# One core, token tower: last group routed in two halves, first group added by tiles, weights of the second expert early

## The chip, the core and the metric

The kernel runs on 1 core of one Trainium2 chip. The metric is the device time of one execution in microseconds (us); the median of three runs is given, and one execution was profiled. Engines are named as in the profile: PE is TensorE, PEld its weight load, DVE is VectorE, ACT is ScalarE, POOL is GpSimd, SP is SyncE, which here only issues DMAs.

## The reference

4 x 1024 token ids become rows of 256 features. `h` is the embedding row plus a positional table. Then two residual blocks follow, each on the layer-normed `h`:

```python
h = emb_table[x] + pe
h = h + attn(_layernorm(h))      # retention with 16 heads, then a gated ffn of 682 hidden features
h = h + ffn(_layernorm(h))       # mixture of experts
```

The mixture of experts sends each of the 4096 tokens to the best 2 of 32 experts (softmax over 32 logits, the two weights normed to sum 1). An expert takes at most C = 308 tokens, in the order of the tokens; what comes later is dropped. Each expert computes `gelu(xe @ w1 + b1) @ w2 + b2` with 256 to 1024 to 256 features, and the weighted rows are added to their tokens:

```python
pos_all = jnp.cumsum(oh, axis=0) - 1          # place of a token in its expert, by counting
he = jax.nn.gelu(jnp.einsum('ecd,edf->ecf', xe, w1) + b1[:, None, :], approximate=False)
ye = jnp.einsum('ecf,efd->ecd', he, w2) + b2[:, None, :]
```

## The kernel before, in words

**Groups.** The 4096 tokens are worked in G = 8 groups of 512 (4 tiles of 128 rows). `steps` runs step 0 to step 8 by hand: step s does the first block's retention of group s ("first") beside the ffn of group s - 1 ("second"), with the head of group s + 1 ("ahead": gather of the embedding rows, table, two norms, transposes `xT`, `queries`). Step 0 has no ffn yet, step 8 (s == G) has only the ffn of the last group and its routing. Each engine has its own program (SP from L321, POOL L395, ACT L545, DVE L774, PE L1175), with the order of the work written out by hand in `step`, and semaphores between them.

**Precision.** Most products are taken three times: a matrix is split into a high part (ACT casts it to float32r) and a low part (DVE subtracts the high part), and high x high, high x low and low x high are summed (`split_product` L1200, `product` L1508). All products issue from one line, L1181.

**Start.** SP loads indices, the table `pe_tab`, constants; POOL gathers four tiles (`gather` L396). When all four have landed, SP loads the weights (L330 to L332) and POOL adds the table to all four tiles (`head`, L411). DVE takes their statistics (`head_stats`), POOL two roots (`head_roots`), DVE norms (`head_norm`), ACT makes `an` (`normed`, L551), behind its casts of the weights Wq, Wk, Wg (L567 to L571). PE transposes `an`, ACT takes it twice (`xT`, L558), DVE makes `xnl` (L828), and PE starts `queries` (L1226).

**Retention.** A step takes four chunks of 128 tokens: `score` (L1273) into four banks, `mask` on DVE (L899, tile `sm`), then `chunk` (L1304) with the masked product, the state and `kv`. GpSimd takes the roots of the head-wise norm (`grst`, L480). `keep_busy(b, n)` (L1192) issues n matmuls of a constant into a free bank; each shows as two matmul records, and their results are not used.

**Ffn.** `glu(j)` on PE makes two halves of one hidden tile, ACT the silu `su` (`u`, L584), DVE the gate and the split; `ffn_out(0)` and `ffn_out(1)` (L1407) sum into banks 4 and 5. `ffn_out(0)` waits for all silus (L1411). DVE adds and norms half by half (`ffn_sum` L1025, `next_rows` L1013) into `pl`, the rows that go to the experts.

**Routing.** PE transposes `pl` (L1470), ACT copies it, PE makes logits, ACT and PE transpose them back, DVE finds the two best experts (L1087 to L1110), POOL takes a power for the weights (`ed`, L501), PE counts by products with triangles of ones (`count`, L1208), DVE sets the slots (`place_rows`, L852), and POOL scatters the rows to `xe` in memory with eight indirect DMAs, one for each tile and choice (`scatter`, L447).

**Experts.** `experts` (L189) runs 32 parts in order. PE: `first_layer(e, m)` for eight hidden tiles, six products each, and between them `second_layer(e - 1, m - 1)`, six products each. ACT applies gelu (L755), DVE casts and subtracts (`heh` L1159, `hel` L1161). Within expert e, W2 of e is split at m = 1, 2 (half of the low part on POOL, `w2_low` L505) and W1 of e + 1 at m = 4, 5; the rows of e + 1 are transposed at m = 5 (`to_features` L1488), and `xe_low` follows at m = 6. SP loads W1 and W2 of e + 1 when those of e have been split (L377 to L388). An expert's output is taken by DVE (`take_y` L1143, tile `yT`), transposed (`to_tokens` L1497), weighted by ACT (`weighted` L738, tile `yw`) and added to the result in memory by three indirect DMAs on POOL (`scatter_add` L517), which wait until those of the expert before have landed. After the last expert's part come its `second_layer` and the outputs of experts 30 and 31.

## Time and profile before

| | before |
|---|---|
| runs, us | 1058.43, 1060.76, 1060.34 (median 1060.34) |
| profiled execution's own time, us | 1060.22 |
| its span, us | 1058.4 |
| mean granted TensorE clock | 0.981 |
| PE, PEld, DVE, ACT, POOL busy | 93%, 83%, 77%, 53%, 55% of the span |

The span goes from the first to the last instruction; the execution's own time has a little more around it. Times in the profile are us from the span's start. A timeline row gives start, duration, engine, line of the kernel, operation, out<-in with partitions x elements, and how many instructions are merged; in brackets stands the idle time before it and what released it. The granted clock is in parts of full speed: 1.00 is 2.4 GHz, 0.50 is 1.2 GHz. GpSimd and SP rows that issue a DMA show the issue, not the transfer.

### The profile page before, as it was taken

The page shows a single profiled execution, that of the slowest core. Times are in us where ns is not written, and L with a number is a line of the kernel's source. Part 1 is how long each engine was busy: PE and PEld are TensorE (multiplying, and loading weights), DVE is VectorE, ACT ScalarE, POOL GpSimd, SP SyncE. Part 2 cuts the span into 40 slices and gives each one's busy share as a digit, 9 for nine tenths or more (in the row PEclk, how much of TensorE's full clock was granted, in tenths as well). Part 3 has the DMA queues.
Part 4 walks back from the last instruction along what each step waited for, and adds up shares of the span by engine and source line. Part 5 has one row for each costly group of instructions (what it writes and reads, how often), then busy time and mean ns, then how long its engine had stood idle before and what let it go on. Part 6 is the DMA issues. An engine that isn't in the chain of part 4 may idle for free.

```text
span 1058.4 us, 24201 instructions
## 1 busy us (share of the span) xinstructions
PE 983.1 (93%) x8854; PEld 879.4 (83%) x8854; DVE 814.5 (77%) x1813; ACT 565.8 (53%) x1023; POOL 582.5 (55%) x439
## 2 busy tenths in 40 slices
PE   1889999999999999998887999999999999999993
PEld 0757887878788888876737999999999999999993
DVE  4666878788787978776527888888888888888981
ACT  3435554545545455543215666666666666666661
POOL 6163567565757667544232366555655557555654
PEclk9899999999999999999997999999999999999997
DMA  8763020111111010003013665666556765566532
GB/s 259 189 162 96 2 81 23 56 46 41 61 41 51 23 54 9 31 7 103 30 50 117 195 190 168 168 200 202 169 180 173 207 190 169 167 198 204 170 96 33
DMA packets 52060, 122.04 MB, mean 115 GB/s; under 512 B 9796, under 2 KB 36222, under 8 KB 43795
## 3 DMA queue, kind: packets, MB, share of 16 engines
q1 hardware_dynamic: 32307, 101.22, 29.8%
q0 software_dynamic: 19680, 19.82, 9.7%
q8 instruction: 50, 0.82, 0.3%
q14 instruction: 23, 0.19, 0.1%
HBM read 90.60 MB, written 33.36 MB: 117 GB/s over the span
## 4 chain that ended last, share of the span: by engine, by line
PE 73%; DVE 8%; POOL 8%; issue 6%; DMA 2%; ACT 2%; POOLq 0%; SPq 0%; ACTq 0%
PE bank L1181 66%; POOL xe L457 3%; DVE sm L904 2%; PE bank L1502 2%; POOL out L523 1%; PE bank L1493 1%; DMA out<-yw,meta 1%; PE bank L1195 1%; POOL hres L411 1%; DVE prodl L896 1%; POOL hf L469 1%; POOL hres L403 1%; DVE small L787 1%; POOL small L480 1%; PE bank L1470 1%
## 5 line engine op out<-in xcount | busy, mean ns | idle before, releaser
L755 ACT ACTIVATE he<-bank,B 128x308 f32<-128x308 f32 x256 | 132.8, 519 | 171.2 <-PE bank L1181 165.5
L509 POOL TENSOR_TENSOR W2l<-W,W2h 128x1024 fp32r<-128x1024 f32 x32 | 100.9, 3152 | 183.8 <-ACT W2h L736 183.8
L1159 DVE CAST heh<-he 128x308 fp32r<-128x308 f32 x256 | 139.8, 546 | 57.6 <-ACT he L755 57.4
L523 POOL DMA_INDIRECT out<-yw,meta x96 | 158.5, 1651 | 34.7 <-issue 30.0
L1181 PE MATMUL bank<-xeh,W1h 128*128 128x308 f32 x512 | 163.9, 320 | 7.1 <-issue 5.9
L1181 PE MATMUL bank<-xel,W1h 128*128 128x308 f32 x512 | 157.4, 307 | 0.0
L1181 PE MATMUL bank<-heh,W2h 128*128 128x308 f32 x512 | 156.7, 306 | 0.7 <-DVE yT L1146 0.7
L1181 PE MATMUL bank<-xeh,W1l 128*128 128x308 f32 x512 | 156.7, 306 | 0.0
L1181 PE MATMUL bank<-hel,W2h 128*128 128x308 f32 x512 | 155.9, 304 | 0.0
L1181 PE MATMUL bank<-heh,W2l 128*128 128x308 f32 x512 | 155.5, 304 | 0.0
L1161 DVE TENSOR_TENSOR hel<-he,heh 128x308 fp32r<-128x308 f32 x256 | 122.8, 480 | 8.8
L480 POOL TENSOR_TENSOR small<-small,half 128x16 f32<-128x16 f32 x32 | 94.1, 2942 | 42.7 <-DVE small L931 42.7
L1181 PEld LDWEIGHTS bank<-xeh,W1h 128*128 128x128 f32 x512 | 98.0, 191 | 8.7 <-issue 7.7
L1181 PEld LDWEIGHTS bank<-xel,W1h 128*128 128x128 f32 x512 | 98.2, 192 | 0.0
L1181 PEld LDWEIGHTS bank<-xeh,W1l 128*128 128x128 f32 x512 | 97.9, 191 | 0.0
L1181 PEld LDWEIGHTS bank<-heh,W2h 128*128 128x128 f32 x512 | 96.4, 188 | 1.6 <-DVE yT L1146 0.9
L904 DVE TENSOR_TENSOR sm<-bank,const 128x512 f32<-128x512 f32 x128 | 79.5, 683 | 22.8 <-PE bank L1181 22.4
L1181 PEld LDWEIGHTS bank<-heh,W2l 128*128 128x128 f32 x512 | 96.6, 189 | 0.0
L1181 PEld LDWEIGHTS bank<-hel,W2h 128*128 128x128 f32 x512 | 96.3, 188 | 0.0
L457 POOL DMA_INDIRECT xe<-pl,slot x64 | 64.0, 999 | 25.6 <-issue 18.6
L1134 DVE TENSOR_TENSOR W1l<-W,W1h 128x1024 fp32r<-128x1024 f32 x64 | 77.9, 1218 | 0.0
L1181 PE MATMUL bank<-x2h,Winh 128*128 128x512 f32 x160 | 66.5, 416 | 0.8 <-issue 0.8
(213 smaller groups left out, 2369.3 us busy)
## 6 DMA issues: line engine op xcount, KB each, us to landing
W<-w SPq DMA_DIRECT2D x64, 1024.0 KB, 5.9
xe<-pl SPq DMA_DIRECT2D x1, 10062.0 KB
xr<-xe SPq DMA_DIRECT2D x32, 314.4 KB
pe_tab<-positions SPq DMA_DIRECT2D x8, 512.0 KB, 4.6
out<-hf SPq DMA_DIRECT2D x8, 512.0 KB, 3.2
out<-yw,meta POOLq DMA_INDIRECT x96, 6.7
Win<-w_in SPq DMA_DIRECT2D x1, 1364.0 KB
xe<-pl,slot POOLq DMA_INDIRECT x64
```

The source lines that it names most:

```text
L403: pool.indirect_dma_start(hres[par][:, j, :], None, emb, bass.IndirectOffsetOnAxis(ap=idxg[:, j:j + 1], axis=0)).then_inc(emb_landed, 16)
L457: pool.indirect_dma_start(xe, bass.IndirectOffsetOnAxis(ap=slot[:, 2 * j + k:2 * j + k + 1], axis=0), pl[:, j, k, :], None, bounds_check=E ...
L480: pool.tensor_tensor(grst[:, H * c:H * (c + 1)], gvar[:, H * c:H * (c + 1)], half[:, 0:H], ALU.pow).then_inc(grst_set, 1)
L509: pool.tensor_tensor(W2l[b][:, t, :], W2[:, t, :], W2h[b][:, t, :].bitcast(f32), ALU.subtract).then_inc(w2l_also, 1)
L523: pool.indirect_dma_start(out, bass.IndirectOffsetOnAxis(ap=meta[b][0:SR[j], j, 0:1].bitcast(i32), axis=0), yw[b][0:SR[j], j, :], None, co ...
L755: act.activation(he[:, m % 2, :], bank[m % 4][:, 0:C], ACT.Gelu, bias=B1_col(e, m)).then_inc(h1_taken, 1)
L904: dve.tensor_tensor(sm[:, q, :, :], bank[q][:, :].rearrange("p (h n) -> p h n", h=4), causal.unsqueeze(1).to_broadcast([P, 4, P]), ALU.mul ...
L1134: dve.tensor_tensor(W1l[b][:, k, :], W1[:, k, :], W1h[b][:, k, :].bitcast(f32), ALU.subtract).then_inc(w1l_set, 1)
L1159: dve.tensor_copy(heh[b][:, m, :], he[:, m % 2, :]).then_inc(heh_set, 1)
L1161: dve.tensor_tensor(hel[b][:, m, :], he[:, m % 2, :], heh[b][:, m, :].bitcast(f32), ALU.subtract).then_inc(hel_set, 1)
L1181: return pe.matmul(o, l, r, start=start, stop=stop, skip_group_check=loose)
L1502: ins = pe.transpose(bank[4 + j // 2][0:SR[j], (j % 2) * D + k * P:(j % 2) * D + (k + 1) * P], yT[:, k, j * SP_:j * SP_ + SR[j]], ident)
```

## The change

- **First group by tiles.** Each of the four gathers of group 0 has its own semaphore (`emb_first`). DVE, not POOL, adds the table, tile by tile, and takes each tile's statistics at once. SP loads the weights when the second tile has landed. `h_set` counts one less from then on.
- **Constants' products placed anew.** ACT loads its table with a silu of one column, makes `an` first, casts Wq alone, then `xT`, then the other weights; DVE likewise splits Wq, then `xnl`, then the rest. In step 0, `keep_busy(5, 2)` stands ahead of the first masked product in place of one behind the next score, and one `keep_busy` ahead of the last `to_tokens`. `keep_busy(0, 17)` behind the routing becomes `keep_busy(4, 14)`, and one stands behind expert 0's transposes.
- **Every step.** `ffn_out(0)` waits for one silu less.
- **Last group in two halves.** In step 8 all engines run `last_routing`: transposes, logits, best two, weights, counts and slots for tiles 0, 1, then 2, 3. Logits are made with tokens on partitions, so the copy and transpose back go. Four scatters follow each half.
- **Second expert's weights early.** W2 of expert 0 and W1 of expert 1 are split ahead of expert 0's first product, W2's low part of expert 0 on DVE alone; SP issues W1 and W2 of expert 1 ahead of the wait for the scatters.
- **Second-last expert's end.** In the last part PE does two `second_layer(30)` per tile for m < 4, then `second_layer(31, m - 4)`; DVE takes y of expert 30 at m = 4, PE transposes it at m = 5, ACT weights it at m = 6.

The diff, cut to its core:

```diff
-            sp.wait_ge(emb_landed, 16 * J)
+            sp.wait_ge(emb_first[1], 16)
             for dst, src in ((Wq, wq), (Wk, wk), (Wg, wg), (Wv, wv), (Wo, wo)):
-                sp.dma_start(dst[:, :, :], src.rearrange("(k p) n -> p k n", p=P)).then_inc(in_w, 16)
-            sp.wait_ge(h_set, 1)
+                sp.dma_start(dst[:, :, :], src.rearrange("(k p) n -> p k n", p=P)).then_inc(in_wq if dst is Wq else in_w, 16)
+            sp.wait_ge(pos_added, J)
...
-            sp.wait_ge(emb_landed, 16 * 2 * J)
+            sp.wait_ge(emb_landed, 16 * J)
...
             steps(sp, step)
+
+            sp.wait_ge(w1l_set, KD)
+            sp.dma_start(W1[:, :, :], w1[1]).then_inc(w1_in, 16)
+            sp.wait_ge(w2l_set, 1)
+            sp.wait_ge(w2l_also, 1)
+            sp.dma_start(W2[:, :, :], w2[1]).then_inc(w2_in, 16)
...
+                wait(sp, xeT_full, KD * e)
                 wait(sp, meta_in_set, e)
                 sp.dma_start(xr[1 - b][:, :, :], xe_e[e + 1]).then_inc(xr_in[1 - b], 16)
+                if first:
+                    return
...
-            scatter(G + 1)
+            for i in range(2):
+                pool.wait_ge(end_dl_set, i + 1)
+                pool.tensor_tensor(ed[:, 2 * i:2 * i + 2], euler[:, 0:2], dl[:, 2 * i:2 * i + 2], ALU.pow).then_inc(end_ed_set, 1)
+            for i in range(2):
+                pool.wait_ge(end_rows_copied, i + 1)
+                pool.wait_ge(end_slot_set, i + 1)
+                pool.wait_ge(end_wt_set, i + 1)
+                for j in (2 * i, 2 * i + 1):
+                    for k in range(2):
+                        pool.indirect_dma_start(
+                            xe, bass.IndirectOffsetOnAxis(ap=slot[:, 2 * j + k:2 * j + k + 1], axis=0),
+                            pl[:, j, k, :], None, bounds_check=E * CP - 1, oob_is_err=False).then_inc(scattered, 16)
...
-            act.wait_ge(in_w, 16 * 5)
-            for high, raw in ((Wqh, Wq), (Wkh, Wk), (Wgh, Wg), (Wvh, Wv)):
+            act.activation(table[:, 0:1], const[:, 0:1], ACT.Silu)
+            normed(0, 0)
+            act.wait_ge(in_wq, 16)
+            act.activation(Wqh[:, :, :], Wq[:, :, :], ACT.Copy).then_inc(w_high, 1)
+            xT(0)
+            act.wait_ge(in_w, 16 * 4)
+            for high, raw in ((Wkh, Wk), (Wgh, Wg), (Wvh, Wv)):
                 if raw is Wv:
-                    normed(0, 0)
                     act.wait_ge(v_centred, 1)
                 act.activation(high[:, :, :], raw[:, :, :], ACT.Copy).then_inc(w_high, 1)
-            xT(0)
...
+                if second and s == G:
+                    act.wait_ge(x2l_set, KD * s)
+                    for i in range(2):
+                        act.wait_ge(end_xT_full, i + 1)
+                        act.activation(xtT[:, :, i * 2 * P:(i + 1) * 2 * P], bank[6 + i][:, :].rearrange("p (k n) -> p k n", k=KD),
+                                       ACT.Copy).then_inc(end_xT_taken, 1)
+                        act.wait_ge(xt_set, 2 * p + i + 1)
+                        act.activation(pl[:, 2 * i:2 * i + 2, 1, 0:D], pl[:, 2 * i:2 * i + 2, 0, 0:D], ACT.Copy).then_inc(end_rows_copied, 1)
...
-                    if m == 1 or m == 2:
+                    if (m == 1 or m == 2) and not first:
                         w2_high(e, b, m - 1)
                     if m == 3 and (not isinstance(e, int) or e > 1):
                         weighted(e - 2, b)
-                    if m in (4, 5) and not last:
+                    if m == 6 and last:
+                        weighted(E - 2, 0)
...
-            head_stats(0, 0, 1)
+            dve.wait_ge(pe_in, 16)
+            for j in range(J):
+                dve.wait_ge(emb_first[j], 16)
+                dve.tensor_tensor(hres[0][:, j, :], hres[0][:, j, :], pe_tab[:, j, :], ALU.add).then_inc(pos_added, 1)
+                dve.wait_ge(pos_added, j + 1)
+                last = dve.bn_stats(st_h[:, j, :], hres[0][:, j, :])
+            last.then_inc(bn, 1)
+            dve.wait_ge(bn, 1)
+            for j in range(J):
+                last = dve.bn_aggr(mv_h[:, j, :], st_h[:, j, :])
+            last.then_inc(stats_h, 1)
             head_norm(0, 0)
...
+            low_part(0, Wql, Wq, Wqh)
...
             xn_low(0)
+            dve.wait_ge(in_w, 16 * 4)
...
+            low_part(1, Wkl, Wk, Wkh)
+            low_part(2, Wgl, Wg, Wgh)
             take_qk(0, 0)
             take_qk(0, 1)
+            low_part(3, Wvl, Wv, Wvh)
...
+                def top(i):
+                    j2 = slice(2 * i, 2 * i + 2)
+                    dve.wait_ge(end_lg_full, i + 1)
+                    mine(dve.tensor_tensor(lgs[:, j2, :], bank[2 + i][:, 0:2 * E].rearrange("p (j e) -> p j e", j=2),
+                                           gb[:, :].unsqueeze(1).to_broadcast([P, 2, E]), ALU.add))
+                    own()
+                    for j in (2 * i, 2 * i + 1):
+                        last = dve.max(m8[:, j, :], lgs[:, j, :])
+                    mine(last)
+                    own()
+                    dve.tensor_tensor(dl[:, j2], m8[:, j2, 1], m8[:, j2, 0], ALU.subtract).then_inc(end_dl_set, 1)
...
+                top(0)
+                chosen(0)
+                weights(0)
+                top(1)
+                place(0)
+                chosen(1)
+                weights(1)
+                place(1)
...
+                if s == G:
+                    ffn_sum(0)
+                    next_rows(0)
+                    ffn_sum(1)
+                    next_rows(1)
+                    last_routing()
+                    return
...
                     for k in range(KD):
                         w1_low(0, 0, k)
+                    for k in range(KD):
+                        w2_low(0, 0, k)
+                    for k in range(KD):
+                        w1_low(1, 1, k)
                     xe_low(0, 0)
                 if not isinstance(e, int) or e > 1:
...
+                    if m == 4 and last:
+                        take_y(E - 2)
+                    if m in (4, 5) and not first and not last:
...
-            take_y(E - 2)
...
+                def features(i):
+                    pe.wait_ge(xt_set, 2 * (G - 1) + i + 1)
+                    for k in range(KD):
+                        for jj in range(2):
+                            last = pe.transpose(bank[6 + i][:, (2 * k + jj) * P:(2 * k + jj + 1) * P],
+                                                pl[:, 2 * i + jj, 0, k * P:(k + 1) * P], ident)
+                    last.then_inc(end_xT_full, 1)
...
+                features(0)
+                token_logits(0)
+                keep_busy(4, 1)
+                features(1)
+                token_logits(1)
+                keep_busy(4, 1)
+                counts(0)
+                keep_busy(4, 2)
+                counts(1)
...
+                    if not second and c == 0:
+                        wait(pe, gate_taken, KD)
+                        keep_busy(5, 2)
...
                 glu(NH - 1)
                 if first:
+                    if not second:
+                        keep_busy(5, 1)
...
-                        wait(pe, u_taken, NH * s)
+                        wait(pe, u_taken, NH * s - 1)
...
-                    keep_busy(0, 3)
+                    last_routing()
+                    return
...
-            count(G + 1)
-            keep_busy(0, 17)
+            keep_busy(4, 14)
...
+                    keep_busy(6, 1)
+                if last:
+                    for m in range(MF):
+                        first_layer(e, b, m)
+                        if m < MF // 2:
+                            second_layer(e - 1, 1 - b, 2 * m)
+                            second_layer(e - 1, 1 - b, 2 * m + 1)
+                        else:
+                            second_layer(e, b, m - MF // 2)
+                        if m == 2:
+                            to_tokens(e - 2)
+                        if m == 5:
+                            wait(pe, yt_taken, SJ * (e - 1))
+                            to_tokens(e - 1)
+                    return
...
-            for m in range(MF):
-                if m == 1:
-                    to_tokens(E - 2)
+            for m in range(MF // 2, MF):
```

## Rows read from the trace of the kernel before

**Rows 1.** Waits of TensorE, whole span: us in total, times, longest.
```profile
PE bank L1181 <- ACT su L590: 4.6, 8, 0.8
```

**Rows 2.** Timeline of the start: start, us, engine, line, idle before and its releaser.
```profile
13.19 1.40 DVE L787 BATCH_NORM_STATS2 small<-hres 128x6 f32<-128x256 f32 x4 [4.69 <-POOL hres L411]
17.43 1.04 POOL L427 TENSOR_TENSOR small<-small,half 128x4 f32<-128x4 f32 x1
19.11 1.69 ACT L555 ACTIVATE an<-a,small 128x256 f32<-128x256 f32 x4
25.72 0.77 PE L1181 MATMUL bank<-xnh,Wqh 128*128 128x512 f32 x1 [2.84 <-DVE xnl L831]
```

**Rows 3.** Timeline of the last routing to expert 0's rows; no weight row.
```profile
528.36 0.73 DVE L1021 TENSOR_SCALAR pl<-hf,small 128x256 f32<-128x256 f32 x2 [0.81 <-POOL small L487]
533.03 0.29 DVE L1089 TENSOR_TENSOR lgs<-bank,gb 128x128 f32<-128x128 f32 x1 [3.94 <-PE bank L1224]
538.27 2.36 DVE L1134 TENSOR_TENSOR W1l<-W,W1h 128x1024 fp32r<-128x1024 f32 x2
536.55 14.84 PE L1195 MATMUL bank<-const 128*128 128x512 f32 x34
539.31 1.10 POOL L457 DMA_INDIRECT xe<-pl,slot  x1 [4.20 <-DVE slot L870]
548.39 0.97 POOL L457 DMA_INDIRECT xe<-pl,slot  x1 [0.30 <-issue]
554.16 0.76 PE L1493 MATMUL bank<-const,xr 104*128 104x104 f32 x6 [2.76 <-DMA xr<-xe]
```

**Rows 4.** Timeline of step 0, TensorE.
```profile
44.30 1.94 PE L1181 MATMUL bank<-sm,vz 128*32 128x128 f32 x32 [2.27 <-DVE sm L904]
46.16 2.09 PE L1181 MATMUL bank<-qT,kX 32*128 32x128 f32 x32
50.95 1.06 PE L1181 MATMUL bank<-sm,vz 128*32 128x128 f32 x32
51.94 1.17 PE L1181 MATMUL bank<-qT,kX 32*128 32x128 f32 x32
71.91 1.09 PE L1445 MATMUL bank<-const,ret 128*128 128x128 f32 x8 [1.41 <-DVE ret L937]
```

**Rows 5.** Busy time by stretch in step 0; PEclk is the granted clock.
```profile
core 0: us, PE busy (x) PEld busy (x) DVE busy (x) ACT busy (x) POOL busy (x), PEclk, DMA share, GB/s
44.00:46.00 2.00, 1.70 (x32) 1.38 (x32) 0.38 (x2) 0.00 (x0) 0.00 (x0) 0.50 0.80 201
```

**Rows 6.** Timeline at the end of step 2's ffn, ScalarE and TensorE.
```profile
182.08 1.69 ACT L555 ACTIVATE an<-a,small 128x256 f32<-128x256 f32 x4
184.14 1.03 PE L1189 MATMUL bank<-const,an 128*128 128x128 f32 x8
```

**Rows 7.** The page's DMA issues: operation xcount, KB each, us to landing.
```profile
W<-w SPq DMA_DIRECT2D x64, 1024.0 KB, 5.9
```

**Rows 8.** Timeline: expert 1's first product, TensorE.
```profile
571.99 0.60 PE L1181 MATMUL bank<-xeh,W1h 128*128 128x308 f32 x1 [5.73 <-issue]
```

**Rows 9.** Chain that ended last, 60 products of one expert: start, us, what.
```profile
985.51 8.56 PE bank L1181 x60
```

**Rows 10.** Timeline of the end, all engines.
```profile
1031.98 0.52 ACT L755 ACTIVATE he<-bank,B 128x308 f32<-128x308 f32 x1 [1.18 <-PE bank L1181]
1033.29 0.98 DVE L1146 TENSOR_SCALAR yT<-bank,B 128x308 f32<-128x308 f32 x2
1034.32 0.41 PE L1181 MATMUL bank<-heh,W2h 128*128 128x308 f32 x1 [0.67 <-DVE yT L1146]
1035.28 0.82 PE L1502 MATMUL bank<-const,yT 128*104 128x128 f32 x6
1038.05 1.62 POOL L523 DMA_INDIRECT out<-yw,meta  x1 [1.61 <-ACT yw L744]
1046.34 1.60 POOL L523 DMA_INDIRECT out<-yw,meta  x1 [2.88 <-DMA out<-yw,meta]
```

More of the change, by code:

```diff
@@ L120, in build @@
         two_ones = sb("two_ones", [P, 1])
+        table = sb("table", [P, 2])
         euler = sb("euler", [P, J])
@@ L226, in build @@
         slots_empty = sem("slots_empty")
+        emb_first = [sem(f"emb_first{j}") for j in range(J)]
+        pos_added, in_wq = sem("pos_added"), sem("in_wq")
         first_idx_in, idx_in, emb_landed = sem("first_idx_in"), sem("idx_in"), sem("emb_landed")
@@ L497, in step @@
                     pool.tensor_tensor(r_2, ve_2, half[:, 0:J], ALU.pow).then_inc(r_2_set, 1)
-                if second:
+                if second and s < G:
                     wait_apart(pool, dl_set, s)
@@ L717, in _ @@
             steps(act, step)
+            act.activation(table[:, 1:2], const[:, 0:1], ACT.Gelu)
             act.wait_ge(in_moe, 32)
@@ L800, in head_stats @@
             def head_stats(g, par, n_bn):
-                wait(dve, h_set, g + 1)
+                wait(dve, h_set, g)
                 stats(hres[par], st_h, mv_h, stats_h, n_bn)
@@ L843, in _ @@
             xn_low(0)
+            dve.wait_ge(in_w, 16 * 4)
+            for n, (v, rows_) in enumerate(((Wv[:, :, :].rearrange("p k (h d) -> p (k h) d", d=HD), KD * H),
+                                            (row[:, 0, :].rearrange("p (h d) -> p h d", d=HD), H))):
+                mean = vmean[:, 32 * n:32 * n + rows_]
+                dve.tensor_reduce(mean, v, AX.X, ALU.add).then_inc(vmean_set, 1)
+                dve.wait_ge(vmean_set, n + 1)
+                dve.scalar_tensor_tensor(v, mean.unsqueeze(2).to_broadcast([P, rows_, HD]), -1.0 / HD, v,
+                                         ALU.mult, ALU.add).then_inc(v_centred, 1)
+            low_part(1, Wkl, Wk, Wkh)
+            low_part(2, Wgl, Wg, Wgh)
             take_qk(0, 0)
             take_qk(0, 1)
+            low_part(3, Wvl, Wv, Wvh)
             for n, (low, raw, high) in enumerate([(Winl[:, k, :], Win[:, k, :], Winh[:, k, :]) for k in range(KD)] + [
@@ L1123, in _ @@
             steps(dve, step)
-            place_rows(G + 1)
             def xe_low(e, b):
@@ L1153, in part @@
                         w1_low(0, 0, k)
+                    for k in range(KD):
+                        w2_low(0, 0, k)
+                    for k in range(KD):
+                        w1_low(1, 1, k)
                     xe_low(0, 0)
@@ L1161, in part @@
                     dve.tensor_tensor(hel[b][:, m, :], he[:, m % 2, :], heh[b][:, m, :].bitcast(f32), ALU.subtract).then_inc(hel_set, 1)
-                    if m == 2:
+                    if m == 2 and not first:
                         w2_low(e, b)
-                    if m in (4, 5) and not last:
+                    if m == 4 and last:
+                        take_y(E - 2)
+                    if m in (4, 5) and not first and not last:
                         w1_low(e + 1, 1 - b, m - 4)
@@ L1401, in step @@
                 if first:
+                    if not second:
+                        keep_busy(5, 1)
                     wait(pe, ret_taken, J * (s + 1))
@@ L1454, in out_proj @@
                         return
+                    if not second and j == 0:
+                        pe.wait_ge(in_w, 16 * 4)
                     wait(pe, gg_set, KD * (s + 1))
```

123 lines of the change are left out of this document (100 added, 23 removed).

## The prediction

> **What bounds the kernel now.** I read the waits of TensorE over the whole span first, then the timelines of the start, of step 0, of the last step with the first experts, and of the end. From step 1 to step 7, and again from the third expert to the last, TensorE works almost without a gap; there the time is its own work, and the change leaves that alone but for one small wait per step. [Rows 1]: TensorE waits 8 times, 4.6 us in all, for ScalarE's `su`. The rest of the change lies in three places where TensorE stands or runs slowly: the start (no real product before 25.72, [rows 2]), the way from the last ffn through the routing to the first experts (a wait of 2.76 for rows, [rows 3]), and the chain of scatter-adds at the end.
>
> **Start.** Before, the position table is added to all four tiles by one GpSimd instruction, and VectorE's statistics start at 13.19 and end at 14.6; ScalarE casts weights first and makes `an` from 19.11 to 20.80 [rows 2]. After, VectorE, which idles 4.69 ahead of 13.19 and so is free at 8.5, does per tile an addition (a quarter of the 1.2 that 1024 columns take in [rows 3], and an overhead: 0.38), its statistics (1.40/4 = 0.35) and a hand-over (0.03): 4 x 0.76 = 3.0, so the statistics end at 11.55, 3.0 earlier. The fourth tile is needed at 10.8; I count the gathers as landed by then, and where they are later, this term shrinks one for one. Before, the second root's `r2` ends at 18.47, 3.9 behind the statistics [rows 2]; after, near 15.45. ScalarE no longer has casts and a table load ahead of it, so `an` runs 15.55 to 17.25: 3.55 earlier. One cast of Wq, the transposes, `xT` and `xnl` follow as before: the first product goes from 25.72 to about 22.15. What was pushed back is covered: the casts and low parts of Wk, Wg and the centring of Wv now come behind `xn_low`; by my estimate the low part of Wg is there at 25.4, and TensorE asks for it at 26.5. That 1.1 is the whole cover; beyond it TensorE stands. On SP the weights go out earlier, on POOL the second gather; both queues are waited for by nobody there. Term: **-3.55**, bounds -2 and -4.
>
> **Step 0.** While VectorE masks chunk 0, TensorE idles 2.27, and its next 32 products take 1.94 where the same work takes 1.06 one chunk later; the 32 behind take 2.09 against 1.17 [rows 4]. The granted clock of 44 to 46 is 0.50, so the 1.2 GHz level [rows 5]. Two `keep_busy` (four matmul records, 1.8 at the pace of 14.84 for 34, [rows 3]) now fill the 2.27 gap. If the clock then stays at 2.4 GHz, 0.88 + 0.92 = **-1.8**. Ends: 0 and -2.7. I take -1.8, as the fill is nearly as long as the gap. But something is given back: the transpose of the next group comes earlier against GpSimd's roots, which still set the `ret` that TensorE waits 1.41 for at 71.91 [rows 4]. With a `keep_busy` run ahead of it that goes at full clock, that transpose comes some 1.2 earlier against the roots, and the wait grows to 2.6. The nearest rows are the 2.27 above and 2.76 at 554.16 [rows 3], both followed by half clock; 1.41 was not. So I let the clock fall and the twelve query products lose some **+1.0**, bounds 0 and 2.
>
> **Every step.** `ffn_out(0)` no longer waits for the last silu: 4.6/8 = 0.57 each [rows 1]. But the next transposes need `an`, which ends at 183.77 while they begin at 184.14 [rows 6]: of it 0.37 at most can be had in steps 1 to 6 (I take 0.27, as a semaphore lies between), and all of it in step 7: 6 x 0.27 + 0.5 = **-2.1**, bounds -0.5 and -4. The wait of step 8, the longest at 0.8, is in the next term.
>
> **Last routing in two halves.** Before, the last rows are normed by 529.1 and the logits reach VectorE at 533.03, through transposes of both halves, two copies, 16 products, a copy and a transpose; the slots are done when W1l begins at 538.27, eight scatters issue from 539.31, the last at 548.39, 1.3 apart, and the rows of expert 0 are transposed at 554.16 [rows 3]. After, the first half's transposes, copy and logits run while VectorE still norms the second half, so VectorE goes on at once, at 528.35 (0.77 earlier than 529.1). From logits to slots VectorE took 5.2 for all four tiles; a half has every one of these instructions, small ones whose time hardly depends on their width, so I put it at 4.65, the second half's `top` inside, and the rest of the second half at 3.3. Slots of half 0 stand at 533.0, scatters begin 1.0 later at 534.0, and the second half (slots at 536.3) finds POOL still issuing until 539.2. So all eight move by **-5.3**. Then comes a new neighbour: W1 and W2 of expert 1 (1 MB each, 5.9 to land, [rows 7]) go out on SP at about 538.7 and 541.1, ahead of the rows of expert 0, whose load was alone in front before. SP now waits for the low parts of expert 0's W1 and W2 ahead of that load, but these end at 541.1, and the scatters land near 545.3. I add **+0.3**; bounds 0 and +4. The transposes of expert 0 come at about 549.2.
>
> **Second expert's weights early.** Expert 1's first product stands 17.8 behind those transposes (571.99 - 554.16) [rows 3, 8], as VectorE and ScalarE split W2 of expert 0 and W1 of expert 1 between expert 0's tiles. All that is now done before, while the scatters run: six subtractions at 1.2 [rows 3], from 536.3 with a wait for W1 to about 547.9. What is left is 1.7 to the first product, eight tiles at 6 x 0.143 = 0.86 (60 products take 8.56, [rows 9]), transposes 0.5, and the gelu-to-`xel` tail: 1.7 + 8.6 = 10.3, hence -7.5. Expert 1 then starts at full clock: its first twelve products ran at half clock before (the first shows 0.60), nearly twice 0.143 each, so 1.4 goes, and 0.2 of a later stall: **-9.1**, bounds -6 and -10. But 14 `keep_busy` (34 records for 17 took 14.84, so 12.2, [rows 3]) end near 546.9, and the gap to 549.2 is 2.3. By the same nearest rows the clock falls: **+1.0**, bounds 0 and 2.5.
>
> **End.** The last scatter-add starts at 1046.34 and is released by the landing of expert 30's, begun at 1038.05, which hangs on the transposes of expert 30 at 1035.28 [rows 10]. So those set the end, not the last product. After, they come behind 8 + 8 six-product groups instead of 17 (-0.86), but `second_layer(31, 0)` now needs `yT` of expert 30, and VectorE takes that only after gelu, cast and subtraction of tile 4: gelu's start at 1031.98 to `yT`'s end at 1034.27 is 2.29 [rows 10], so TensorE stands 2.3 where it stood 0.67. Together +0.7. And ScalarE weights the rows behind gelu 6, about 1.4 later after the transposes than before. Term: **+2.1**: expert 30's end, meant to be early, comes late. Bounds +0.5 and +3. That stall, too, I let drop the clock: **+1.2**, bounds 0 and 2.5.
>
> Sum: -3.55 - 1.8 + 1.0 - 2.1 - 5.3 + 0.3 - 9.1 + 1.0 + 2.1 + 1.2 = -16.2. The profiled execution's own time is 1060.22 (span 1058.4 and 1.8 around it), the median of the runs 1060.34, so no correction: **1044**.
>
> **Rivals.**
> - The clock holds over the three gaps (2.6, 2.3, 2.3). For: 1.41 did no harm [rows 4]. Against: 2.27 and 2.76. It gives 3.2 more, 1040.8. Chance 0.27.
> - The 2 MB and expert 0's rows collide: scattered rows and `xr` land about 4 later. For: they share queues and come within 7 us. Against: W1 lands in 5.9 as a rule. 1048. Chance 0.15.
> - VectorE's subtractions hold up GpSimd's descriptors. In the trace the first scatter, issued at 539.31 under the subtraction of 538.27 to 540.63, took 1.10 against 0.97 for the last, with nothing beside it [rows 3]. If four subtractions of 1.2 each stopped the issue wholly, the scatters would end 4.8 later: 1049. The Trainium skill, page "SBUF — State Buffer", section "SBUF: two separate sides", says the port pair that VectorE shares with GpSimd is an exclusive lock, and that descriptors wait while VectorE holds it; it speaks against moving this work under the scatters, and the row here bears it out by 0.13 at most. Chance 0.05.
> - Slower: `xe_low` of expert 0 now stands behind `w1_low` of expert 1 on VectorE, so expert 0 waits for a weight load it doesn't use. I put W1 at 544.6, 2 before it matters; each us beyond goes straight into the time. To end 2 slower than now it would have to land after 565, 26 behind its issue. 1063. Chance 0.03.
>
> **How the numbers follow.** Forecast 1044, chance 0.50. The range of 1037.5 to 1050.5 takes in the clock holding with the start at its better bound, and the two collisions; it leaves out stacked misses. 0.2% (2.1 us) is about what a measurement here can tell from no change; every case but the last lies well beyond it: faster 0.96, same 0.02, slower 0.02.
>
> **What would show it.** First query product near 22; no half clock in step 0's first chunks; and, in times of the trace before (in its own some 6.5 earlier, as start, step 0 and steps have moved), scatters from 534, transposes of expert 0 near 549, expert 1's first product near 560; a 2.3 stall ahead of `second_layer(31, 0)`, and the last scatter-add still released by a landing. Wrong if the scatters don't move by 4 or more, if expert 1 still waits for W1, or if the last scatter-add is released by ScalarE.

## The result: half the forecast gain, and where the rest went

The changed kernel takes 1051.86 us (median of 6 runs, 1048.40 to 1054.72), the kernel before 1060.40 beside it: ratio 0.9921, interval 0.9906 to 0.9935. That is 8.5 us faster where 16 were forecast, and outside the range given. The profiled execution took 1052.91 (span 1051.1), 7.3 below that of before, so 8.9 are to be explained against 1044.

The shift of one and the same instruction from trace to trace, stage by stage, shows where they are:

| up to | before | after | shift in this stage | forecast |
|---|---|---|---|---|
| key transposes of step 0 | 38.73 | 36.88 | -1.85 | -3.55 |
| masked products of chunk 1 | 50.95 | 47.32 | -1.78 | -1.8 |
| products with `Wo` behind step 0 | 76.09 | 74.03 | +1.57 | +1.0 |
| tail product of step 8 | 514.89 | 511.18 | -1.65 | -2.1 |
| transposes of expert 0 | 554.16 | 548.48 | -1.97 | -5.0 |
| transposes of expert 2 | 582.96 | 571.25 | -6.03 | -8.1 |
| transposes of expert 31 | 1014.46 | 1002.77 | 0.0 | 0 |
| end of the execution | 1060.22 | 1052.91 | +4.4 | +3.3 |

**Start and step 0.** Timeline of the changed kernel:

```profile
22.68 2.38 POOL L456 TENSOR_TENSOR a<-a,row 128x1024 f32<-128x1024 f32 x1 [1.55 <-DVE xnl L889]
22.74 0.77 PE L1339 MATMUL bank<-xnh,Wqh 128*128 128x512 f32 x1 [2.84 <-DVE xnl L889]
23.23 2.38 DVE L908 SCALAR_TENSOR_TENSOR Wv<-small,Wv 128x512 f32<-128x512 f32 x1
27.66 0.50 PE L1339 MATMUL bank<-xnh,Wkh 128*128 128x512 f32 x1 [0.52 <-DVE Wgl L882]
27.79 2.44 POOL L436 TENSOR_TENSOR hres<-hres,pe_tab 128x1024 f32<-128x1024 f32 x1
28.84 1.96 DVE L882 TENSOR_TENSOR Wvl<-Wv,Wvh 128x512 fp32r<-128x512 f32 x1
36.88 1.10 PE L1588 MATMUL bank<-const,kT 128*128 128x128 f32 x8 [0.54 <-DVE kT L894]
...
68.31 1.09 PE L1650 MATMUL bank<-const,ret 128*128 128x128 f32 x8 [2.40 <-DVE ret L1083]
70.18 0.63 PE L1339 MATMUL bank<-xnh,Wql 128*128 128x512 f32 x1
```

The first product comes at 22.74 (25.72 in [rows 2]), 0.6 later than forecast. Then the cover of 1.1 is gone: the centring of Wv, 0.69 long before, lies beside GpSimd's sum and takes 2.38, and Wv's low part 1.96 beside the next sum; TensorE waits 0.52 and 0.54. The gap under the mask is filled and nothing there runs slowly any more, as forecast. What it gives back is there too: 2.40 of standstill, where [rows 4] has 1.41, and products 0.43 apart instead of 0.23 (70.18 is one).

**Last routing and first experts.** Timeline, all engines:

```profile
528.19 3.30 PE L1353 MATMUL bank<-const 128*128 128x512 f32 x4
530.47 1.04 POOL L537 DMA_INDIRECT xe<-pl,slot  x1 [1.93 <-issue]
532.90 2.36 DVE L1286 TENSOR_TENSOR W1l<-W,W1h 128x1024 fp32r<-128x1024 f32 x2
533.10 1.88 POOL L537 DMA_INDIRECT xe<-pl,slot  x1 [0.30 <-DVE slot L1005]
535.18 2.35 DVE L1293 TENSOR_TENSOR W2l<-W,W2h 128x1024 fp32r<-128x1024 f32 x2
535.28 1.97 POOL L537 DMA_INDIRECT xe<-pl,slot  x1 [0.30 <-issue]
...
541.31 2.36 DVE L1286 TENSOR_TENSOR W1l<-W,W1h 128x1024 fp32r<-128x1024 f32 x2 [3.78 <-ACT W1h L779]
541.38 2.00 POOL L537 DMA_INDIRECT xe<-pl,slot  x1 [0.30 <-issue]
544.64 0.35 SPq L394 DMA_DIRECT2D xr<-xe  x1
548.48 1.30 PE L1699 MATMUL bank<-const,xr 104*128 104x104 f32 x6 [4.76 <-DMA xr<-xe]
549.58 1.96 PE L1353 MATMUL bank<-const 128*128 128x512 f32 x2
...
561.84 0.38 PE L1339 MATMUL bank<-xeh,W1h 128*128 128x308 f32 x1 [1.45 <-issue]
```

The first scatter is where it was put: 530.47 and the 3.71 by which this trace runs ahead make 534.2, against 534.0. But three scatters take 1.88, 1.97 and 2.00 instead of 0.97. Each of them starts 0.07 to 0.20 behind the start of a subtraction of VectorE (two of 1.2 in each of these rows) and ends 0.9 behind that one's end, which is about its own 0.97: the second began at 535.28 in a subtraction that runs from 535.18 to 536.36 (half of the row), and ended at 537.25. The three wait 2.9 together. The rows of expert 0 are late by as much, the fillers end where they did, and TensorE stands 4.76 instead of the 2.3 forecast. How the two meet differs from execution to execution: in this one the clock was low in the routing too (the four fillers at 528.19 took 3.30, 1.96 in the run with short subtractions below), and the subtractions began 2.4 behind the first scatter; in six other runs with the same scatters they began 1.9 behind it, and the scatters wait 1.4 together.

**The clock** (busy time by stretch; PEclk is the granted clock, where 0.50 is the 1.2 GHz level):

```profile
69.60:74.00 4.40, 4.39 (x12) 3.48 (x13) 2.12 (x3) 0.85 (x2) 1.05 (x1) 0.61 0.67 147
549.50:552.00 2.50, 2.50 (x7) 1.42 (x6) 0.96 (x2) 0.66 (x2) 0.19 (x1) 0.50 0.41 64
1022.60:1026.60 4.00, 3.94 (x18) 3.94 (x19) 0.00 (x1) 0.52 (x1) 2.46 (x2) 0.60 0.49 53
```

Behind each of the three longer standstills (2.40, 4.76, 2.65) it fell, as the forecast had it; the one of 4.76 costs 2.3 (against the run with more fillers below), not the 1.0 allowed for, as transposes and filler run slowly too.

**The end.** Timeline:

```profile
1022.66 0.62 PE L1339 MATMUL bank<-heh,W2h 128*128 128x308 f32 x1 [2.65 <-DVE yT L1299]
1026.72 0.82 PE L1708 MATMUL bank<-const,yT 128*104 128x128 f32 x6
1028.84 1.19 ACT L793 ACTIVATE yw<-bank,meta 104x256 f32<-104x256 f32 x3
1030.88 1.62 POOL L559 DMA_INDIRECT out<-yw,meta  x1 [2.72 <-ACT yw L793]
1038.99 1.60 POOL L559 DMA_INDIRECT out<-yw,meta  x1 [2.70 <-DMA out<-yw,meta]
```

Read against the transposes of expert 31 (1002.77 here, 1014.46 before), expert 30's scatter-add starts 28.1 behind them; before it was 23.6 ([rows 10]). Its rows come behind a stall of 2.65 and 18 products, most of them at low clock, and ScalarE weights them 2.1 behind the start of their transposes, where it was 0.7 in the kernel before.

### The profile page after: what moved, and what is told of

It reads as the page before. It is cut to its first block, busy times and chain, and to the rows that moved or that the text cites. A ratio compares the mean times of both kernels' runs of the same rounds, so it can differ in the third digit from the quotient of the medians.

```text
span 1051.1 us, 24238 instructions
## 1 busy us (share of the span) xinstructions
PE 983.0 (94%) x8847; PEld 878.2 (84%) x8847; DVE 821.1 (78%) x1832; ACT 564.6 (54%) x1024; POOL 578.8 (55%) x438
## 4 chain that ended last, share of the span: by engine, by line
PE 73%; DVE 11%; POOL 6%; issue 4%; ACT 2%; DMA 1%; POOLq 0%; SPq 0%; ACTq 0%; DVEq 0%
PE bank L1339 66%; DVE sm L1050 3%; POOL xe L482 2%; PE bank L1708 2%; PE bank L1699 2%; ACT an L592 1%; PE bank L1353 1%; DVE prodl L1042 1%; PE bank L1347 1%; POOL hres L436 1%; POOL hf L494 1%; DVE small L841 1%; POOL small L505 1%; PE bank L1677 1%; POOL xe L537 1%
## 5 line engine op out<-in xcount | busy, mean ns | idle before, releaser
L545 POOL TENSOR_TENSOR W2l<-W,W2h 128x1024 fp32r<-128x1024 f32 x31 | 97.6, 3149 | 182.8 <-ACT W2h L785 182.8
L1316 DVE CAST heh<-he 128x308 fp32r<-128x308 f32 x256 | 136.8, 534 | 66.0 <-ACT he L808 65.7
L779 ACT ACTIVATE W1h<-W 128x1024 fp32r<-128x1024 f32 x64 | 67.0, 1050 | 8.6 <-DMA W<-w 8.6
```

Source lines behind the costliest of these rows:

```text
L545: pool.tensor_tensor(W2l[b][:, t, :], W2[:, t, :], W2h[b][:, t, :].bitcast(f32), ALU.subtract).then_inc(w2l_also, 1)
L779: act.activation(W1h[b][:, k, :], W1[:, k, :], ACT.Copy).then_inc(w1h_set, 1)
L1316: dve.tensor_copy(heh[b][:, m, :], he[:, m % 2, :]).then_inc(heh_set, 1)
```

## The experiments

All are edits of the changed kernel; ratios are to the kernel before on the same chip, to be held against 0.9921.

**The end of the kernel before.** In the last part `first_layer(m)` with `second_layer(30, m - 1)`, and `take_y(30)`, `weighted(30)` behind the part:

```diff
-                        if m < MF // 2:
-                            second_layer(e - 1, 1 - b, 2 * m)
-                            second_layer(e - 1, 1 - b, 2 * m + 1)
...
-                    if m == 4 and last:
-                        take_y(E - 2)
...
+            take_y(E - 2)
...
-                    if m == 6 and last:
-                        weighted(E - 2, 0)
...
+            weighted(E - 2, 0)
```

> The changed kernel with the end of the kernel before: expert 30's second layer spread over all eight tiles of expert 31, expert 30's rows taken, transposed and weighted behind the last tile. Theory A (the early end is a loss: it opens a stall of 2.65 at 1022.66, drops the clock for the 18 products behind it, and puts the weighting of expert 30's rows 1.4 later): the time falls by 4.4 us, between 3.4 and 5.0, to about 1047.5; expert 30's first scatter-add starts 23.6 behind the transposes of expert 31 instead of 28.1. Rival B (the end is bound by the chain of scatter-adds and landings alone, whatever TensorE does): no change, within 1 us. Rival C (only the stall of 2.65 counts, not the clock nor the order on ScalarE): 2 us less.

1046.52, ratio 0.9867 (0.9851 to 0.9883). The first scatter-adds of experts 30 and 31 stand 23.6 and 31.8 behind expert 31's transposes (999.82), against 28.1 and 36.2: 4.45 earlier. Theory A, by the rows. The time fell by 5.3, more than the 5.0 allowed: in the profiled execution the transposes of expert 31 already came 2.95 earlier than in the changed kernel's, ahead of anything that was edited.

```profile
999.82 0.70 PE L1697 MATMUL bank<-const,xr 104*128 104x104 f32 x6
1023.41 1.62 POOL L559 DMA_INDIRECT out<-yw,meta  x1 [1.79 <-ACT yw L793]
1031.59 1.60 POOL L559 DMA_INDIRECT out<-yw,meta  x1 [2.77 <-DMA out<-yw,meta]
```

**Short subtractions.** Each subtraction ahead of expert 0 in four pieces:

```diff
-                    for k in range(KD):
-                        w1_low(0, 0, k)
...
+                    cut = 1024 // 4
...
+                            for i in range(4):
+                                t = slice(1024 * k + cut * i, 1024 * k + cut * (i + 1))
+                                piece = dve.tensor_tensor(flat[0][:, t], flat[1][:, t], flat[2][:, t].bitcast(f32), ALU.subtract)
+                            piece.then_inc(done[k], 1)
```

> The six subtractions that VectorE makes under the scatters are cut into four pieces of 256 columns each; same work, same place. Theory A (a scatter that starts while a subtraction runs waits for the end of that one instruction): the scatters that took 1.88, 1.97 and 2.00 take 1.0 to 1.35, the last one ends 2.0 to 2.9 earlier against the first, the transposes of expert 0 come as much earlier, and the time falls by 2 to 3.5 us (the shorter gap may save some of the low clock too). Rival B (a scatter waits until VectorE is through with the whole run of subtractions, or the slow scatters wait for the transfers of W1 and W2 on the DMA engines): the long scatters stay at 1.9 to 2.0 or grow, and the time stays within 1 us.

1050.08, ratio 0.9898 (0.9884 to 0.9913).

```profile
532.55 1.20 POOL L537 DMA_INDIRECT xe<-pl,slot  x1 [0.31 <-issue]
534.05 1.04 POOL L537 DMA_INDIRECT xe<-pl,slot  x1 [0.30 <-issue]
539.36 0.97 POOL L537 DMA_INDIRECT xe<-pl,slot  x1 [0.30 <-issue]
542.92 0.35 SPq L394 DMA_DIRECT2D xr<-xe  x1
1019.70 0.41 PE L1344 MATMUL bank<-heh,W2h 128*128 128x308 f32 x1 [2.65 <-DVE yT L1299]
```

The scatters wait 0.43 together instead of 2.94: theory A for what holds them. The time gains less (1.8 by the medians; the intervals of the two ratios overlap), because a second wait shows: the fetch of the rows starts 2.59 behind the last scatter's end (540.33), where the changed kernel's trace and that of before have 1.26.

**More fillers.** `keep_busy(4, 14)` becomes `keep_busy(4, 19)`.

> 19 pairs of filling products ahead of expert 0 instead of 14. Theory A (the clock falls because TensorE stands still for 4.76 ahead of expert 0's transposes): five pairs more take 4.4, the gap shrinks to about 0.4, the granted clock stays at full level from 547 to 555, and the time falls by 2.0 to 3.0 us (transposes 1.30 to 0.7, filler 1.96 to 0.9, fourteen products of expert 0 at 0.26 to 0.14 apart). Rival B (the clock falls for something else, such as the transfers or VectorE's and ScalarE's work): the half level stays and the time changes by less than 0.5. Rival C (the fillers come too late and push the transposes back): slower by up to 1.

1049.70, ratio 0.9902 (0.9884 to 0.9920). Timeline and stretches:

```profile
540.41 0.97 POOL L537 DMA_INDIRECT xe<-pl,slot  x1 [0.30 <-issue]
540.47 2.36 DVE L1286 TENSOR_TENSOR W1l<-W,W1h 128x1024 fp32r<-128x1024 f32 x2 [3.91 <-ACT W1h L779]
547.21 0.76 PE L1699 MATMUL bank<-const,xr 104*128 104x104 f32 x6
```

```profile
547.00:550.00 3.00, 2.58 (x15) 1.63 (x15) 0.86 (x2) 0.75 (x2) 0.38 (x2) 1.00 0.61 127
```

Theory A, by the rows: without the gap the clock stays up, and expert 1's first product stands 11.0 behind expert 0's transposes, not 13.4. The time (2.0 by the ratios, whose intervals overlap) could not show it alone. The first two rows are a second test of the hold: this scatter started 0.06 ahead of the subtraction, not 0.07 behind it as at 541.38, and took 0.97, not 2.00. Here the scatters wait 1.4 in all, and the fetch 2.3.

**Second expert's weights late.** The loads, casts and subtractions of expert 1's weights go back among expert 0's tiles.

```diff
-            sp.dma_start(W1[:, :, :], w1[1]).then_inc(w1_in, 16)
...
-            sp.dma_start(W2[:, :, :], w2[1]).then_inc(w2_in, 16)
...
-                    for k in range(KD):
-                        w2_low(0, 0, k)
-                    for k in range(KD):
-                        w1_low(1, 1, k)
```

> Only the early preparation of the second expert's weights is undone: its W1 and W2 are fetched, rounded and subtracted among expert 0's tiles as in the kernel before; all else stays changed. Theory A (the early weights cost 2.0 by holding up scatters, and bring 4.4 between the transposes of expert 0 and expert 1's first product and 1.4 in expert 1's clock): slower by 3.8 us, between 2.5 and 5; the last scatter ends about 2 earlier and expert 1's first product stands 17 to 18 behind the transposes of expert 0 instead of 13.4. Rival B (what the early weights save is lost whole to the held scatters): within 1 us. Rival C (my sum: they save 8.1 here): slower by 8.

1054.90, ratio 0.9943 (0.9930 to 0.9956). From the transposes of expert 0 to expert 1's first product 17.6 (13.4 in the changed kernel), while those transposes come 3.2 earlier against the last step: the scatters wait 0.4, and the fetch starts 1.28 behind the last. So the early weights are worth 3.1 by the rows (up to the transposes of expert 2, against the last step) and 2 to 3 by the time: theory A, at its lower end. In this run, as with the short subtractions, the stall of 2.65 at the end left the clock up (products 0.41, not 0.62).

**W2 behind the rows**, with the short subtractions: `sp.dma_start(W2, w2[1])` moved from ahead of expert 0's rows to behind expert 1's.

> As with the short subtractions, and W2 of expert 1 is fetched behind expert 1's rows instead of ahead of expert 0's. Theory A (with the scatters ending earlier, their landing meets the transfer of W2: 2.59 from the last scatter's end to the fetch of the rows, against 1.28 where neither W1 nor W2 of expert 1 was fetched ahead): that distance goes back to about 1.3, the transposes of expert 0 come 1.3 earlier and the time falls by 1.0 to 1.5 against the short subtractions alone (1050.1), while ScalarE, which rounds W2 of expert 1 at 564, still finds it landed. Rival B (W1, not W2, is what the scatters meet, or the distance is chance): no change.

1046.49, ratio 0.9875 (0.9861 to 0.9890).

```profile
72.39 0.40 PE L1344 MATMUL bank<-xnl,Wqh 128*128 128x512 f32 x1
538.45 0.97 POOL L537 DMA_INDIRECT xe<-pl,slot  x1 [0.30 <-issue]
540.69 0.35 SPq L391 DMA_DIRECT2D xr<-xe  x1
544.36 0.76 PE L1704 MATMUL bank<-const,xr 104*128 104x104 f32 x6 [2.53 <-DMA xr<-xe]
```

1.27 from the last scatter's end to the fetch: theory A, and it is worth the 1.3 expected, by which the transposes of expert 0 come earlier behind step 0's products with `Wo`. The time fell by more (2.4 by the ratios), but not through this edit: behind the gap of 2.53 the clock fell as with the short subtractions (products of 0.46 at 547.33), while it stayed up behind step 0's 2.40 (0.40 at 72.39, where the changed kernel has 0.63 at 70.18), worth 1.3 in the trace.

**Step 0's gap.** `keep_busy(5, 2)` ahead of the transposes of the scaled rows becomes `keep_busy(5, 4)`.

> In step 0, four filling products are added (two more calls) between the next group's transposes and the transposes of the scaled rows, where TensorE stood for 2.40. Theory A (the standstill of 2.40 drops the clock, and the twelve query products lose 1.54): the gap shrinks to about 0.6, the products at 69.6 run at full level, and the time falls by 1.3 to 1.6. Rival B (the low level there comes from something else): no change; Rival C (the fillers end later than the rows): slower by up to 0.5.

1050.57, ratio 0.9908 (0.9893 to 0.9923): the gap is 0.69, the products with `Wo` start at 72.41 instead of 74.03. Theory A by the rows; the time alone (1.4) is near what the runs can tell.

**The start, three tries.** First VectorE's order:

```diff
+            low_part(1, Wkl, Wk, Wkh)
+            low_part(2, Wgl, Wg, Wgh)
             dve.wait_ge(in_w, 16 * 4)
...
             low_part(3, Wvl, Wv, Wvh)
+            take_qk(0, 2)
+            take_qk(0, 3)
```

> Only the order of VectorE's work in the start is altered: the low parts of Wk and Wg come ahead of the centring of Wv, and the keys are taken ahead of the low parts of the ffn weights. Theory A (TensorE waited 0.52 for Wg's low part and 0.54 for the keys, because the centring of Wv took 2.38 beside GpSimd's sum of 22.68 to 25.06, where it took 0.69 in the kernel before with GpSimd idle): both waits go, step 0 starts 1.0 earlier, the time falls by 1.0, and the centring, now outside that sum, takes 0.7 while one of the subtractions takes longer in its place. Rival B (the casts that were pushed back are too much for VectorE in any order, the waits only move): within 0.3. The change is near what the runs can resolve, so the rows decide.

1052.66, ratio 0.9928 (0.9915 to 0.9941): nothing gained, theory A's gain falls. By the rows it is a loss: the products with `Wo` start at 75.99, 2.0 later. The time does not show it, largely because the clock stayed up behind the 2.65 at the end.

```profile
23.06 2.87 DVE L882 TENSOR_TENSOR Wgl<-Wg,Wgh 128x512 fp32r<-128x512 f32 x1
26.56 0.69 DVE L910 SCALAR_TENSOR_TENSOR Wv<-small,Wv 128x512 f32<-128x512 f32 x1
27.61 3.13 DVE L910 SCALAR_TENSOR_TENSOR row<-small,row 128x256 f32<-128x256 f32 x1
40.13 1.95 PE L1341 MATMUL bank<-qT,kX 32*128 32x128 f32 x32 [3.29 <-DVE vz L1119]
```

The centring is back at 0.69, but whatever stands beside GpSimd's sums takes 2.9 or 3.1 in its place, and TensorE waits 3.29 for `vz`. So another order is no cure: the wait goes to whatever meets GpSimd's sums. The second try moves the first of them, `a_plus_bo(0, 0)`, behind `pool.wait_ge(qk_taken, 4)`:

> VectorE's order is that of the changed kernel again; instead GpSimd makes its sum of the first group's rows and the output bias (2.38 long) behind the taking of the keys, not beside VectorE's centring of Wv. Theory A (an operation of VectorE with two operands in SBUF that starts beside such a GpSimd operation waits for its end, so it was the sum that stretched the centring from 0.69 to 2.38): the centring takes 0.7, the waits of 0.52 and 0.54 in the start go, step 0 begins 1.0 earlier, the time falls by about 1. Rival B (the centring is slow for another reason, as the arrival of Wv): it stays at 2.4 and the time stays. As reordering VectorE only moved the wait, a third way is open: another operation meets GpSimd's second sum (the next group's rows, 2.4) instead, and half of the gain is lost.

1050.67, ratio 0.9907 (0.9890 to 0.9924). The centring takes 0.69 and the wait of 0.52 goes, but the low part of Wv meets the second sum (2.62) and the wait for the keys grows to 0.99: the third way. By the rows 0.16 of gain is left (68.15 for 68.31 at the transposes of the scaled rows); what the run shows beyond that is the clock, which here stayed up behind the 2.41 in step 0. The third try, both sums late, was made on top of all the others.

**All together**, and with it the two variants of the end. For the end of 14 groups, alone:

```diff
-                        if m < MF // 2:
-                            second_layer(e - 1, 1 - b, 2 * m)
-                            second_layer(e - 1, 1 - b, 2 * m + 1)
...
+                    for m, upto in enumerate((0, 1, 3, 5, 7, MF, MF, MF)):
...
+                        while done < upto:
+                            second_layer(e - 1, 1 - b, done)
```

> Expert 30's second layer is through after 14 groups of six products of the last part instead of 16 (before) or 12 (changed kernel): two groups each behind tiles 2, 3 and 4 of expert 31, then its tiles 6 and 7 cover the taking of expert 30's rows; these are weighted behind the last gelu. Theory A (the end hangs on when expert 30's rows are weighted, and a standstill of TensorE there only costs where it moves that): expert 30's first scatter-add 21.8 to 22.3 behind the transposes of expert 31 (28.1 in the changed kernel, 23.6 with the old end), now released by the landing of expert 29's; the time falls by 6 against the changed kernel and by 0.8 to 1.6 against the old end: near 1045.3. Rival B (the old end is as early as the chain of scatter-adds allows): the same as with the old end, 1046.5.

1046.89, ratio 0.9878 (0.9863 to 0.9892): by the time no better than the old end, which is rival B. By the rows expert 30's scatter-add starts 22.8 behind expert 31's transposes instead of 23.6 (21.8 to 22.3 was expected), held by the one before it.

> All together: the sum of the first group late on GpSimd, four filling products more in step 0, the short subtractions, W2 of expert 1 behind expert 1's rows, 16 pairs of fillers ahead of expert 0, and expert 30 through after 14 groups. Theory A (each cause lies in its own stage and the gains add): against the changed kernel (1051.9) 1.0 for the start, 1.4 for step 0, 5.4 for the scatters with their landing, 0.5 for the last low clock ahead of expert 0, and 4.6 for the end: 12.9, near 1039, between 1037.5 and 1041; at the full level nearly throughout. Rival B (the gains overlap: what the chain ahead of expert 0 saves is taken by another wait): 1042 or more.

1040.89, ratio 0.9812 (0.9798 to 0.9826), 11 below the changed kernel: the gains add, up to 2, and 1.0 of that is the start, where by the rows nothing was gained (first masked product at 42.86, 42.58 in the changed kernel). The granted clock is 1.00 from 68 to 1022. The five runs lie within 0.7 of each other, where those of the changed kernel spread over 6.3; but the next two versions, with the clock up as long, spread over 2.9 and 2.8.

> As all together, with the end of the kernel before in place of the 14 groups. Theory A (the chain of scatter-adds, 8.3 an expert, bounds both ends; the 14 groups bring 0.5): 0.3 to 0.8 slower than all together. Rival B (the old order leaves TensorE waiting 0.67 and loses nothing else): equal within 0.3, not to be told apart by the time, only by when expert 30's first scatter-add starts behind the transposes of expert 31.

1042.08, ratio 0.9831 (0.9814 to 0.9847); in the trace the last scatter-add starts 31.8 behind expert 31's transposes, 30.9 with 14 groups. Theory A, by 0.8 in the rows and 1.2 in the medians, though the intervals of the two ratios overlap.

> As all together, and GpSimd makes its second sum of the start too (the next group's rows, 2.43) only when the keys are taken, ahead of the first. Theory A (in the start it is always one of GpSimd's two sums that some operation of VectorE with two operands in SBUF waits for; with the first one moved, the low part of Wv took 2.72 in place of 0.68, and TensorE waited 1.09 for the keys): the low part of Wv takes 0.7, the wait of 1.09 goes, step 0 begins 1.0 earlier, and the time falls by 1.0 against all together (1040.9), to about 1039.9. Rival B (VectorE's queue is simply too long there): the wait for the keys stays above 0.5. Rival C (the sums, now beside VectorE's masks of step 0, stretch those): the gain is eaten in the first chunks.

1040.53, ratio 0.9808 (0.9795 to 0.9821).

```profile
23.16 0.69 DVE L911 SCALAR_TENSOR_TENSOR Wv<-small,Wv 128x512 f32<-128x512 f32 x1
28.11 0.68 DVE L885 TENSOR_TENSOR Wvl<-Wv,Wvh 128x512 fp32r<-128x512 f32 x1
38.29 2.38 POOL L456 TENSOR_TENSOR a<-a,row 128x1024 f32<-128x1024 f32 x1
38.69 2.48 DVE L1053 TENSOR_TENSOR sm<-bank,const 128x512 f32<-128x512 f32 x4 [2.08 <-PE bank L1347]
```

Theory A by the rows: no operation of VectorE is stretched, TensorE no longer waits for the keys, and the first masked product stands at 41.23 instead of 42.86. The masks, whose one operand lies in PSUM, run beside the sum of 38.29 unharmed (2.48 for four, as without it). Of the 1.6, 1.5 is still there at the transposes of expert 31 in the trace (994.73 for 996.26); the medians show only 0.4. This is the lowest median, 11.3 below the changed kernel, but the intervals do not tell it from all together.

## Why the prediction was wrong

The stages and signs were right; the size was not, and most of the difference has one cause that the prediction had named and set aside in one of its two directions: VectorE and GpSimd hold each other up. Of the 8.9, 2.9 are held scatters, 1.3 the longer low clock behind them, and 1.1 operations of VectorE held beside GpSimd's sums in the start. The rest is 0.4 to 1.1 in each of five terms.

- **The failed step** is the chance of 0.05 for "VectorE's subtractions hold up GpSimd's descriptors", and its sentence that the row bears it out by 0.13 at most. In the sum it is the term of the last routing, -5.3 and +0.3, which puts the hold at nothing: -2.0 was measured. The scatter of that row, at 539.31, began 0.14 before the running subtraction ended (the row of 2.36 holds two), so it could show no more. The timeline of the kernel before has rows, in its start, that do show it, and the prediction did not use them:

```profile
18.52 0.69 DVE L822 SCALAR_TENSOR_TENSOR Wv<-small,Wv 128x512 f32<-128x512 f32 x1
18.65 1.56 POOL L403 DMA_INDIRECT hres<-emb,idxg  x1 [0.18 <-issue]
21.75 0.68 DVE L826 TENSOR_TENSOR Wvl<-Wv,Wvh 128x512 fp32r<-128x512 f32 x1
21.78 1.47 POOL L403 DMA_INDIRECT hres<-emb,idxg  x1 [0.30 <-issue]
```

  Gathers that began in a VectorE instruction of 0.7 took 0.5 to 0.6 longer than the 0.97 of the last scatter in [rows 3]. The cost in the routing is 2.9 in the profiled run; the 4.8 that the prediction gave the rival is too much, as a start loses only the rest of the one running subtraction.
- **Routing in halves**: the first scatter right within 0.2, the rows of expert 0 3.0 late. In other runs of the same code the scatters wait 1.4, but the fetch starts 1.6 to 3.1 behind the last one instead of 1.26: the rival of the colliding 2 MB (0.15) holds too, at 0.3 to 1.8 in place of its 4, and moving W2 took it away. By what W2's load delays the landing is not shown. The two make up the routing's miss between them; their shares vary.
- **Second expert**: -6.0 instead of -8.1. Expert 1 starts at full clock, as forecast. Of the 2.1 missing, 1.3 is the clock ahead of it (2.3 for 1.0), since the late rows made the gap 4.76 instead of 2.3. The other 0.7 is the way from expert 0's transposes to expert 1's first product: 11.0 with the clock up (more fillers, all together), where the sum had 10.3.
- **Start**: 0.6 of the first product, as VectorE's first sum began at 8.91 instead of 8.5 and a tile took 0.81 instead of 0.76; 1.1 because "the cover of 1.1" did not hold against GpSimd's two sums. The last run shows that it was they.
- **Step 0, steps**: the fill as forecast, its give-back 0.6 dearer, the steps' waits for `su` gone as said ([rows 1] have no counterpart any more) and worth 0.45 less.
- **End**: right in kind, stall 2.65 for 2.3, in all +4.4 for +3.3. Undoing it gave 4.45 back. In four runs with the same end the clock stayed up, and expert 30's scatter-add stood 26.7 behind the transposes of expert 31: so 3.1 is the order (2.1 forecast) and 1.4 the clock (1.2).
- **The clock** fell at all three places in the profiled execution, but not in every one: the end's 2.65 was followed by the low level in four of the eight traces that have it, step 0's 2.40 in six of nine. And in the kernel before it had fallen behind a gap of 1.74 (six filler records at 63.51 took 4.40, 2.74 in the changed kernel). Here the forecast of one value for each gap was too simple.

The Trainium skill, page "SBUF — State Buffer", section "SBUF: two separate sides", says of the port pair that VectorE shares with GpSimd that whichever operation starts first has it for the whole instruction, and counts a VectorE operation with two SBUF inputs among those that lock out a GpSimd operation that reads SBUF. The runs agree for the scatter: started 0.07 behind the subtraction it took 2.00, started 0.06 ahead 0.97; with pieces of 256 columns, 1.20 at most; and a mask with one operand in PSUM was not slowed by a sum. In one point the measurement differs: the subtraction that began 0.06 behind a scatter was not blocked (2.36 for two, as elsewhere).

## What to carry over

Before moving VectorE work with two SBUF operands under GpSimd's transfers, or under GpSimd's own sums, find rows where such a pair already starts together, and price the rest of the longest single instruction for each start; short instructions or another place in time cure it, another order of the same engine did not. A filler is sized for a gap, so whatever comes late behind it also costs the clock. Work that is made early for the last-but-one unit is worth only what the chain behind it (here 8.1 to 8.3 from the last-but-one expert's scatter-add to the last one's) lets through.

## Not expected of the hardware

The hold lasts to the end of the one running instruction, not of a run of them: VectorE's next subtraction did not keep the scatter waiting, nor was VectorE delayed (2.36 for two, with a scatter begun inside the first, at 541.31, and with one begun just ahead of it, at 540.47). And equal standstills of 2.4 to 2.7 cost the clock in some executions and not in others. The spread of the runs is not explained by them alone: 6.3 us with the three gaps of the changed kernel, 0.7, 2.9 and 2.8 in the three versions whose trace has the clock up from 68 to 1022, but 1.6 with the second expert's weights late, where all three were open (2.40, 2.35, 2.65).
